# Query stacks in rows of 32, an earlier third row of B, and half of the key parts written from the ScalarE queue

## The diff under test

Each query stack's DMA of 64 rows (32 rows, broadcast twice) becomes two of 32 rows, so a stack takes five DMAs and not three. The eight DMAs of key parts of batches 2 and 3 are issued by ScalarE, ahead of its first `decay`, and not by SP. The third row of B is issued ahead of stacks 2 and 3, and not behind them. GpSimd clears buffers 2 and 3 behind the first step of its loop, and not ahead of the loop.

```diff
--- before.py
+++ after.py
@@ -352,9 +352,11 @@
                     sp.wait_ge(ev("s_mm"), 4 * (v - 2) + 1)
                 b, n = v // 4, v % 4
                 for j in range(2):
-                    sp.dma_start(QSR[v % 4][64 * j:64 * j + 64, j].bitcast(F32),
-                                 parts[0][b, n, j].rearrange("d w u t -> (d w) (u t)").unsqueeze(0).broadcast_to(
-                                     [2, 2 * HD, 2 * S])).then_inc(ev("stack%d" % (v % 2)), 16)
+                    for r in range(2):
+                        row = 64 * j + 32 * r
+                        sp.dma_start(QSR[v % 4][row:row + 32, j].bitcast(F32),
+                                     parts[0][b, n, j].rearrange("d w u t -> (d w) (u t)")
+                                     ).then_inc(ev("stack%d" % (v % 2)), 16)
                 sp.dma_start(KSR[v % 4].bitcast(F32), parts[1][b, n].rearrange(
                     "j r d u t -> (j r d) (u t)").unsqueeze(1).broadcast_to([64, 2, 2 * S])
                              ).then_inc(ev("stack%d" % (v % 2)), 16)
@@ -372,6 +374,8 @@
                 if b % 2 == 0:
                     sp.wait_ge(ev("lo"), 2 * b + 2)
                 split_out(b, 0, QT, 1)
+                if b >= 2:
+                    return
                 if b % 2 == 0:
                     sp.wait_ge(ev("hi"), 2 * b + 4)
                 split_out(b, 1, KHI.bitcast(F32), 0)
@@ -387,14 +391,16 @@
             stacks(1)
             parts_out(2)
             parts_out(3)
-            sp.wait_ge(ev("parts0"), 16 * 12)
-            sp.wait_ge(ev("parts1"), 16 * 12)
+            b_row(2)
+            sp.wait_ge(ev("parts0"), 16 * 8)
+            sp.wait_ge(ev("parts1"), 16 * 8)
+            sp.wait_ge(ev("k_parts"), 16 * 8)
             sp.wait_ge(ev("zero"), 2)
             sp.wait_ge(ev("dt_sum"), KD)
             stacks(2)
             stacks(3)
             for s in range(0, 2 * NS, 2):
-                if s // 2 + 2 < NS:
+                if 2 < s // 2 + 2 < NS:
                     b_row(s // 2 + 2)
                 v = (s - OFF) // 2 + 4
                 if 4 <= v < NPAIR // 2:
@@ -539,16 +545,19 @@
 
             for k in range(KD):
                 own(pool.tensor_scalar(Y[:, k, :], U[:, k, :], pch[:, k, TAPS + 1:TAPS + 2], 1.0, ALU.mult, ALU.mult))
-            pool.wait_ge(ev("parts0"), 16 * 12)
-            pool.wait_ge(ev("parts1"), 16 * 12)
-            own(pool.memset(QSR[2][64:, 0].bitcast(F32), 0.0))
-            own(pool.memset(QSR[3][64:, 0].bitcast(F32), 0.0))
-            own(pool.memset(QSR[2][0:64, 1].bitcast(F32), 0.0))
-            pool.memset(QSR[3][0:64, 1].bitcast(F32), 0.0).then_inc(ev("zero"), 1)
             for m in range(2 * NS):
                 sum_states(m)
                 if m + 2 < 2 * NS:
                     scan_inputs(m + 2)
+                if m == 0:
+                    pool.wait_ge(ev("dbu"), 3)
+                    pool.wait_ge(ev("parts0"), 16 * 8)
+                    pool.wait_ge(ev("parts1"), 16 * 8)
+                    pool.wait_ge(ev("k_parts"), 16 * 8)
+                    own(pool.memset(QSR[2][64:, 0].bitcast(F32), 0.0))
+                    own(pool.memset(QSR[3][64:, 0].bitcast(F32), 0.0))
+                    own(pool.memset(QSR[2][0:64, 1].bitcast(F32), 0.0))
+                    pool.memset(QSR[3][0:64, 1].bitcast(F32), 0.0).then_inc(ev("zero"), 1)
 
 
             pool.wait_ge(ev("scales"), 2)
@@ -697,8 +706,19 @@
                 act.activation(OV[:], bank[O_BANK][:, 0:S], ACT.Copy
                                ).then_inc(ev("o_out"), 1)
 
+            def key_parts_out(part, tile):
+
+                for b in (2, 3):
+                    for k in range(KD):
+                        act.dma_start(parts[1][b, :, :, part, :, k].rearrange("v j d t -> (v j) d t"),
+                                      tile[:, k, b * S:(b + 1) * S]).then_inc(ev("k_parts"), 16)
+
             for i in range(4):
                 values_out(i)
+            act.wait_ge(ev("hi"), 8)
+            key_parts_out(0, KHI.bitcast(F32))
+            act.wait_ge(ev("lo"), 8)
+            key_parts_out(1, KT)
             act.wait_ge(ev("dt_sum"), KD)
             act.wait_ge(ev("a_neg"), 1)
             decay(0)
@@ -707,8 +727,7 @@
                 g = (s + 1) // GP
                 turnover = s % GP == GP - 1 and 0 < g < NGRP
                 if s == 0:
-                    act.wait_ge(ev("parts0"), 16 * 12)
-                    act.wait_ge(ev("parts1"), 16 * 12)
+                    act.wait_ge(ev("k_parts"), 16 * 8)
                     max_parts(0, 0)
                 if turnover:
                     max_parts(g, 0)
@@ -1420,7 +1439,7 @@
 
                 g, u, r, v = n // GP, n % 2, n // 2 % 4, n // 2
                 if u == 0:
-                    pe.wait_ge(ev("stack%d" % (v % 2)), 48 * (v // 2 + 1))
+                    pe.wait_ge(ev("stack%d" % (v % 2)), 80 * (v // 2 + 1))
                 if n:
                     pe.wait_ge(ev("mx"), n)
                 for j in range(2):
```

## What the kernel has to compute

```python
# attention of layer 0 (16 heads of 16, causal), q and k from quantised projections
attn = einsum('bhsd,bhtd->bhst', q, k) / sqrt(D)
attn = softmax(where(causal, attn, NEG_INF))
out = einsum('bhst,bhtd->bhsd', attn, v)
...
# scan: z gates it at the end only, so the scan doesn't wait for the attention
def step(state, inp):
    d, b, c, u = inp
    dA = exp(d[..., None] * A)
    state = state * dA + (d * u)[..., None] * b[:, None, :]
    return state, einsum('bdn,bn->bd', state, c)
```

## Baseline

| | |
|---|---|
| time, median of 3 runs | 494.17 us (493.99 to 494.81) |
| the profiled execution's own time, and its span on core 0 | 491.35 us, 489.6 us |
| spans of the 8 cores | 483.3 to 489.6 us |
| busy over the span: PE, DVE, ACT, POOL | 355.0, 326.8, 221.0, 224.2 us |
| mean granted TensorE clock, core 0 | 0.855 |
| 101.5 to 258 us, the loop but its ends: PE, DVE, ACT, POOL busy; DMA share; clock | 99.09, 110.50, 62.02, 112.94 of 156.50 us; 0.27; 0.81 |
| 258 to 284 us, the last steps of the loop: the same | 19.82, 17.61, 12.48, 19.42 of 26.00 us; 0.05; 0.94 |
| chain of waits, 101.55 to 257.88 us | 12 waits for the DMA of KST, 7.33 to 9.43 us each |

### Profiler output for the unedited kernel

One profiled execution on the slowest core, in us unless ns is written; L12 is line 12 of the kernel. 1 busy time (PEld: TensorE's weight loads), 2 busy tenths in 40 slices (PEclk: granted clock), 3 DMA queues, 4 the chain that ended last, 5 costly groups with the idle time before them and its releaser, 6 DMA issues.

```text
span 489.6 us, 5709 instructions; the slowest of 8 cores (483.3 to 489.6 us)
## 1 busy us (share of the span) xinstructions
PE 355.0 (73%) x1946; PEld 234.6 (48%) x1959; DVE 326.8 (67%) x632; ACT 221.0 (45%) x468; POOL 224.2 (46%) x165
## 2 busy tenths in 40 slices
PE   4997325566576475666668749588968898799997
PEld 2443112344344344344435414347745877686675
DVE  2989964587758485867777687998997423553422
ACT  2649521245344243424354413989954533572321
POOL 7553874698848577685858790004730000000000
PEclk9789755588878787977788968899999879999999
DMA  7703451422222132322220040030045914000000
GB/s 210 239 7 130 155 180 62 153 93 79 83 73 64 51 87 82 86 86 87 86 81 6 2 171 0 14 160 0 1 192 188 331 64 173 0 2 0 1 0 11
DMA packets 15311, 42.75 MB, mean 87 GB/s; under 512 B 1545, under 2 KB 6674, under 8 KB 14002
## 3 DMA queue, kind: packets, MB, share of 16 engines
q1 hardware_dynamic: 15282, 42.39, 26.6%
HBM read 37.99 MB, written 4.39 MB: 87 GB/s over the span
## 4 chain that ended last, share of the span: by engine, by line
PE 40%; DMA 23%; DVE 16%; SPq 7%; ACT 6%; POOL 4%; issue 3%; POOLq 0%; ACTq 0%; DVEq 0%
PE bank L1321 32%; DMA KST<-k_parts 21%; PE decays L1321 5%; SPq L355 3%; SPq L332 2%; DVE rm L1164 2%; DMA k_parts<-QK 1%; POOL QK L505 1%; DVE stats L927 1%; DVE XN L953 1%; DVE XN L1139 1%; SPq L328 1%; ACT PRT L689 1%; ACT PROD L755 1%; PE decays L1681 1%
## 5 line engine op out<-in xcount | busy, mean ns | idle before, releaser
L530 POOL TENSOR_TENSOR Y<-Y,PROD 128x1024 f32<-128x1024 f32 x32 | 75.4, 2357 | 47.4 <-DVE PROD L1067 47.4
L1059 DVE TENSOR_TENSOR_SCAN DA<-decays,scan_mem 128x1024 f32<-128x1024 f32 x32 | 73.1, 2283 | 24.6 <-issue 14.0
L1321 PE MATMUL bank<-KST,QST 128*128 128x128 f32 (+1 forms) x128 | 34.1, 386 | 62.4 <-DMA KST<-k_parts 54.8
L520 POOL TENSOR_TENSOR scan_mem<-DTU,QTC 128x1024 f32<-128x1024 f32 x32 | 75.2, 2351 | 6.7 <-DMA QTC<-rows_b 5.5
L1321 PEld LDWEIGHTS bank<-KST,QST 128*128 128x128 f32 x128 | 26.5, 257 | 69.8 <-DMA KST<-k_parts 57.1
L669 ACT ACTIVATE decays<-UD,A 128x510 f32<-128x510 f32 x64 | 41.3, 678 | 37.2 <-DVE DA L1059 31.3
L1048 DVE TENSOR_REDUCE MX<-bank 128x2 f32<-128x512 f32 x32 | 22.0, 689 | 36.2 <-PE bank L1321 36.1
L1321 PE MATMUL bank<-PRT,ATTN 128*17 128x256 f32 (+1 forms) x256 | 29.5, 353 | 19.0 <-ACT PRT L691 17.7
L1067 DVE TENSOR_TENSOR PROD<-DA,bank 128x1024 f32<-128x1024 f32 x32 | 39.1, 1222 | 3.3 <-issue 0.5
L681 ACT ACTIVATE MR<-bank 24x256 bf16<-24x256 f32 x24 | 9.0, 374 | 55.3 <-PE bank L1321 55.3
L1321 PE MATMUL bank<-QST,KST 128*128 128x512 f32 x64 | 32.8, 513 | 0.0
(11 more groups left out here) (352 smaller groups left out, 869.0 us busy)
## 6 DMA issues: line engine op xcount, KB each, us to landing
QTC<-rows_b SPq DMA_DIRECT2D x16, 512.0 KB, 9.0
QST<-q_parts SPq DMA_DIRECT2D x32, 128.0 KB
KST<-k_parts SPq DMA_DIRECT2D x16, 256.0 KB
WEA<-we_dram SPq DMA_DIRECT2D x4, 768.0 KB, 9.7
QK<-wkv_dram SPq DMA_DIRECT2D x1, 2048.0 KB, 7.7
WQ<-wq_dram SPq DMA_DIRECT2D x1, 2048.0 KB, 8.8
UD<-wo_dram SPq DMA_DIRECT2D x1, 2048.0 KB, 8.3
X<-x_dram SPq DMA_DIRECT2D x1, 1024.0 KB, 7.4
```

Source lines behind the costliest of these rows:

```text
L520: pool.tensor_tensor(DBU[:, half].rearrange("p (k n) -> p k n", k=KD), DTU[:, :, cs], BROW[:, i % 2, cs].unsqueeze(1).broadcast_to([P, KD, ...
L530: pool.tensor_tensor(ys, ys, PROD[:, m % 2].rearrange("p (k b) l -> p k (b l)", k=KD), ALU.add).then_inc(ev("y_acc"), 1)
L1059: dve.tensor_tensor_scan(ST.rearrange("p g l -> p (g l)"), decays[:], DBU[:, m % 2], 0.0, ALU.mult, ALU.add).then_inc(ev("scan"), 1)
L1321: return pe.matmul(o, l, r, start=start, stop=stop)
```

## On the chip

New time over old: 0.9052, so faster.

The changed kernel takes 447.64 us (median of 4 runs, 444.62 to 448.95) beside 494.08 us of the kernel before on the same chip (493.39 to 494.81): a ratio of 0.9052, 95% interval 0.899 to 0.9113. The forecast was 455 us, with a range of 446 to 467. In some executions of the later runs the cores of one die (0 to 3 or 4 to 7), sometimes of both, had a lower granted clock and took longer behind the loop, so that for these runs single executions in which that did not happen, called undisturbed, and the stages of the loop are compared.

The account below looks back on a forecast made before the run. The prediction took the loop to be bound by the reading of stacks. It summed 33 us in the loop and 6 us at its start to 39 us: 494.2 - 39 = 455 us, 8 times in 10 between 446 and 467 us.

Parts of the forecast that it names:

- Reading the slow end as two engines: End of a stack's DMA: the last 3.5 us at 50 GB/s are two engines carrying the query DMAs.
- Landing in about 6 us in place of 10.2, five issues at 0.5 us: Loop, freed buffer to landed stack: about 6 us, from five 0.5 us issues and some 3.5 us behind the last.
- 10.3 us for a stack, 33 us in all: Middle of the loop: 10.3 us for a stack with remaining waits, 2.7 us less, 12 times, 33 us.
- GpSimd sets the pace, VectorE close behind: Loop, once stack waits nearly vanish: GpSimd, its steps starting 4.6 us apart, sets the pace, VectorE close behind.
- 6 us at the start of the loop: Loop's start: GpSimd's waits of 8.20 and 5.49 us both go; with clearing now in the loop, 6 us gained.
- Nothing changes behind the loop: Behind the loop: no change in time.
- The rival: Loop: 32-row DMAs still use two engines; more issues cost 12 x 1.0 us, start returns 6: 500 us; slower 0.04.

## Afterwards

### Why the prediction was right, and where it was not

**The main cause.** The query DMAs of 64 rows, whose outermost dimension is a broadcast of 2, ran on two of the 16 DMA engines: a level 52 GB/s at a DMA share of 0.13 for the last microseconds of a stack's reading. With DMAs of 32 rows and nothing else changed, the kernel took 443.92 us beside 493.0 to 497.2 us, and a stack 9.62 us in place of 13.17. Writing the same 64 rows in one DMA with 64 outermost gave 9.65 us; going back to an outermost 2 with four small DMAs gave 12.60 us and the share of 0.13 again. So it is the size of the outermost dimension, not the number or size of the DMAs, and not a broadcast as such: the DMA of a row of B, broadcast to 128 outermost, has a share of 0.79 in the changed kernel when it is alone on the engines. An outermost dimension of 2 that is no broadcast was not run. The Trainium skill, DMA: Bandwidth & Descriptors, "Rules for kernel authors", says that a leading broadcast of c copies confines a DMA to at most c engines; these traces agree, with 0.13 of 16 engines. The same page, "Why a DMA increments its semaphore by 16 and not by 1", says that the DMAs issued by SP take the lowest-numbered of the engines; no trace here numbers the engines, but both query DMAs of a stack together leave only two busy, which fits.

**Reading the slow end as two engines: right.** It was read from the level 50 GB/s with a tenth of the engines busy, though 350 GB/s had just been reached, with nine tenths of them busy. The finer share of 0.13 is 2.1 engines of 16.

**Landing in about 6 us in place of 10.2, five issues at 0.5 us: right, somewhat too high.** It is 5.0 us: 1.73 us to the key DMA's issue (the four ahead of it took 0.42 us each) and 3.3 us from there. The 10.2 us were those of one stack, among the longest; the median of the twelve on that core is 9.6 us.

**10.3 us for a stack, 33 us in all: mis-sized.** It is 9.64 us, 42.4 us in all. The median over the cores before is 13.17 us, not the 13.0 taken from one, and 12 times 2.7 us is 32.4 us. The larger part is what was allowed for waits that would remain: 1.1 us a stack on top of two steps of 4.6 us. No wait for a stack remained between 92 and 216 us, and a stack took 0.44 us more than these two steps.

**GpSimd sets the pace, VectorE close behind: not borne out, though the two are nearly even.** Both are busy for over 90% of the time, but between 92 and 216 us GpSimd waits 12.9 us for VectorE's product, and no wait of VectorE for GpSimd shows. VectorE's steps start 4.44 and 4.88 us apart, in turn, for long stretches: 2.28 + 1.22 + 0.69 + 0.41 us for scan, product and two maxima, less overlap, and every second step the heads' output. Two such steps are 9.3 us, beside 9.2 us of GpSimd. VectorE's own waits there, 3.0 us for TensorE and 4.4 us that the profile puts down to nothing, are part of what is left up to 9.64 us.

**6 us at the start of the loop, where GpSimd idled 8.20 us for the key parts and 5.49 us for the third row of B, to be won by the earlier row, the later clearing and ScalarE's queue: the sum was near by luck, the cause wrong.** This is the step that failed. The start gave 8.1 us, but with those three parts alone the kernel took 1.0018 of the time before, and the start 34.9 us against 35.4; with rows of 32 alone the start took 27.7 us. GpSimd's 8.20 us wait for the key parts was the same two slow engines once more: the writes of the parts queue behind the query DMAs of stacks 0 and 1. Making those four DMAs fast, and no others, cut the wait to 2.74 us and the start to 28.6 us. Idle time that ends on a DMA was priced as if its issue were late, when it was its queue that was slow.

**Nothing changes behind the loop: right.** 214.6 us from the last scan to the end against 214.4. The last three steps of the loop, which the prediction put at nothing, take 2.1 us more. On core 0 VectorE waits 6.1 us for TensorE's output of heads between 212 and 240 us, beside 2.9 us in the 26 us of the same steps before, and the granted clock there is 0.82 where it was 0.94. What lowered the clock, and how much of the 2.1 us it costs, was not tested.

The middle of the loop gave 9.4 us more than was forecast and the start 2.1 us more, which the last three steps took back. These stages were read in an execution of 444.62 us; the median of the four, 447.64 us, came out 7 us below the forecast and inside its range. The rival, that DMAs of 32 rows might still go over two engines, was priced too high: four DMAs of 32 rows that do go over two engines, for their outermost 2, gave 12.60 us for a stack, and even then the kernel took 484.75 us beside 493.0 to 497.2 us, and not 500 us.

### What to carry to other kernels

When a transfer ends in a plateau of low bandwidth, multiply the DMA share by 16 before counting bytes: a share of 0.13 is two engines. Put the rows outermost, as the 32 or 64 here, and write a broadcast of few copies as one DMA for each copy, or with the copies in the second place. Then look at what queues behind the slow DMA: here it held up stores and other loads that had nothing to do with it, and three changes aimed at those waits gave nothing while it was there, and at most 0.4 us once it had gone.

### What the runs showed of the hardware that was not expected

- The slow DMAs did not make the next issue in the loop longer, but for one: of ten rows of B that SP issued right behind a stack in the kernel before (core 0), eight took 0.59 us, one 0.68 us and one 2.19 us. In the changed kernel the one at 143.37 us took 0.59 us too.
- A query DMA of 64 KB took 0.42 us to issue as 32 rows, and 0.57 to 0.60 us as 16 rows broadcast twice.
- Four DMAs on two engines landed a little sooner than two on two engines with the same bytes: 8.9 to 9.2 us from first issue to landing against 9.4 to 9.6 us (medians by core).
- The mean granted clock of TensorE in the middle of the loop was 0.81 before, where TensorE stood still for each stack's landing and for 37% of the stretch in all, and 0.90 after, where it stood still for 22%. A matmul of KST and QST took 386 ns in the mean before and 353 ns after.
